# Keys and queries scaled by two engines, and stages of a fused transformer block moved: 1 core, Trainium2

## The chip, the cores and the metric

One core of one Trainium2 chip runs the whole kernel in one launch. The metric is device time in microseconds (us), the median of several executions. The engines are TensorE (PE, matrix products; PEld is its weight load), VectorE (DVE), ScalarE (ACT), GpSimd (POOL) and SyncE (SP, which here only issues DMAs). Each works through its own list of instructions in order and waits on semaphores.

## The reference

The input x is 32 sequences of 256 tokens with 128 channels. A block of large attention is followed by a block of small attention and experts:

```python
x = x + _layernorm(_L0_attn_ref(_layernorm(x), ...))
x = x + _layernorm(_L0_ffn_ref(_layernorm(x), ...))

# _L0_attn_ref: 16 heads of 64
q = x @ Wq; k = silu(conv4(x @ Wk)); v = silu(conv4(x @ Wv))
q = group_rmsnorm(q, qnw, 16); k = group_rmsnorm(k, knw, 16)
cum = cumsum(log_sigmoid(x @ Wf + bf))
attn = softmax(where(causal, q k^T * scale + cum_t - cum_s, -inf))
out = attn @ v
out = out / rms(out) * onw * silu(x @ Wg);  return out @ Wo

# _L0_ffn_ref: 16 heads of 8, then 4 experts, the best 2 of each token
h = _rms(x, n1_w); q = _rms(heads(wq)); k = _rms(heads(wk)); v = heads(wv)
x = x + softmax(causal(q k^T)) v @ wo.T      (channels 0 to 31 left alone)
xf = _rms(x, n2_w); wts = top-2 weights of softmax(xf @ gate_w.T)
return x + sum of wts[:, e] * expert_e(xf)   (channels 0 to 31 left alone)
```

## The kernel before

One sequence is one unit of work, and four blocks of work are in flight for different sequences at once, as a software pipeline: in each of the 35 segments block X works on a sequence two ahead (layer norm of x, transposition, gate logits and their logarithm, values), A on one ahead (the large attention), B on the present one (output's norm, small attention, routing, first SwiGLU steps) and E on the one behind (experts, end norm, store). A segment in the middle of the launch is called a period here. The order of the stages on each engine is written out by hand in the five `run(engine, ...)` lists (SP near line 530, GpSimd 697, ScalarE 905, VectorE 1383, TensorE 1766): each list is gone through once in a segment, and what one stage waits for blocks all behind it on its engine. Products in float32 precision are made of float16 pairs, so nearly every transposed or computed operand has a high part (ScalarE, `ACT.Copy` or `Gelu`) and a low part (VectorE, product minus high part).

The places that matter for the change, in order of time in a segment:

- TensorE projects q and k units of 512 columns (`q00`, `k00`, ...; lines 1437 to 1480), ScalarE takes the tanh (L733), VectorE completes the silu (L1079). GpSimd squares k (`square_k`, L604), VectorE sums squares (L1102). In between, the experts' layers (`e2a`, `e3a`, `e0`, `e2b`, `e3b`, `e2c`, L1685) run with their GELU on ScalarE (L870, L871) and their low part on VectorE (L1316). `swiglu_lo` (L1336) makes the low part of the fourth expert's hidden values.
- `root_qk` (L990 to L997 on `root_qk`) finds the inverse roots of all heads in ten small steps. `scale_qk` (L1121) multiplies keys and queries by them, in two halves of 8 heads, all on VectorE: each half is one instruction for k and one for q.
- Small attention: `turn_pads` (L1604) transposes padded keys and queries; `copy_first_k`, `copy_first_q` (L830, L836) and `copy_other_pads` (L840, L845) spread them, the queries in four row groups, on ScalarE. `scores_b` (L1615 to L1620), the exponential (L776) and `values_b` (L1639) follow for 8 pairs of heads.
- Between these pairs, TensorE transposes the scaled keys and queries of large attention in units of two pairs (`k_unit`, `q_unit`, L1498, 4 products each), ScalarE copies the high part (L756 for k, L762 for q), VectorE the low (L1129, L1133). They share two PSUM banks in turn with the pads, so a unit waits until its bank has been read. Units of k are then stacked by 24 DMAs on SP, units of q by 24 DMAs on GpSimd's queue (`stack_q`, L665 to L673), six for each unit.
- `stats_x` (L975, L980 on `mv_a`) takes mean and variance of x on VectorE; `rstd_a` (L592, L594 on `t_a`, `rs_a`) makes the inverse root on GpSimd, and stands ahead of `stack_q` in GpSimd's list.
- Large attention (`scores_a` L1521 to L1523, `exps` L773, `values_a` L1535 to L1537) starts when its first units are stacked. `route_weights` (L1282 to L1310) and `outputs_b` (L1245, L1247) stand on VectorE ahead of it; `turn_out` (L1435 on `ao`) needs the latter.
- At the end, GpSimd multiplies o by its root (`norm_o`, L627, two instructions), VectorE by the gates (`gate_o`, L1166) and takes the logarithm of the forget gates (`gates_log`, L1034 to L1046). TensorE sums the logarithms (`cumulate`, L1489, L1490) and transposes y (`turn_y`, L1566); then the next segment begins with `q00`.

```python
pe.wait_ge(k_normed.sem, seg.of(k_normed, units[-1] // 2 + 1))
pool.wait_ge(a_stats.sem, seg.of(a_stats, 4))
if p == 3:
    pe.wait_ge(*used(seg, "qpT"))
```

The first line holds a unit of k back until its half of the heads is scaled, the second is `rstd_a`'s wait, the last holds the fourth pair of small attention back until all queries are spread.

## Time and profile before

| what | us |
|---|---|
| median of 3 executions | 3315.12 |
| the three executions | 3311.33, 3315.12, 3322.44 |
| the profiled execution, its own time | 3317.48 |
| its span, first to last instruction | 3315.7 |
| mean granted TensorE clock in it | 0.94 of 2.4 GHz |

Rows of the page give the busy time of each engine. Rows of the timeline give the start in us from the span's start, the length in us, engine, line, operation, output<-inputs, count, and in brackets the idle time before it with what ended it. An instruction that waits for something inside the engine, not for a semaphore, is counted from its start, so such a wait shows as length.

### The profile page before, as it was taken

How to read it: one execution, taken by the hardware profiler on the slowest of the kernel's cores; microseconds unless marked ns; L12 is line 12 of the kernel's file. 1: busy time of each engine (PE TensorE's matmuls, PEld its weight loads, DVE VectorE, ACT ScalarE, POOL GpSimd, SP SyncE). 2: the span in 40 equal slices, each digit the busy share in tenths (PEclk: the TensorE clock that was granted, in tenths of full speed). 3: DMA queues.
4: the chain of work that ended last, by engine and by line, in shares of the span. 5: the costliest groups of instructions: out<-in, count | busy, mean ns of one | idle time of the engine just before them, and what ended most of it. 6: DMA issues, size and time to landing. Idle time of an engine off the chain costs nothing. (4 is left out here: it accounts for less than half of the span.)

```text
span 3315.7 us, 58722 instructions
## 1 busy us (share of the span) xinstructions
PE 2703.2 (82%) x21376; PEld 1814.5 (55%) x21376; DVE 2280.5 (69%) x6114; ACT 1633.7 (49%) x2944; POOL 1073.7 (32%) x1536
## 2 busy tenths in 40 slices
PE   0788888888888888888888888888888888888875
PEld 0455565555565555556565556555556555555653
DVE  5467767667776677776777766767767766777663
ACT  0245445555544555544555544555544555554443
POOL 2232333333233333233333323333323333323320
PEclk9799999999999999999999999999999999999987
DMA  3110111111011111011111101111101111101110
GB/s 109 43 43 16 34 45 41 45 45 38 14 43 45 41 45 43 14 37 45 41 45 45 32 18 45 42 44 45 37 14 44 45 41 45 43 23 28 43 41 4
DMA packets 125109, 128.35 MB, mean 39 GB/s; under 512 B 30484, under 2 KB 111768, under 8 KB 124568
## 3 DMA queue, kind: packets, MB, share of 16 engines
q1 hardware_dynamic: 100248, 74.22, 8.5%
q0 software_dynamic: 24576, 50.38, 6.0%
q8 instruction: 173, 2.83, 0.4%
q14 instruction: 112, 0.92, 0.1%
HBM read 18.85 MB, written 4.98 MB: 7 GB/s over the span
## 5 line engine op out<-in xcount | busy, mean ns | idle before, releaser
L773 ACT ACTIVATE probs<-scores 128x768 f32<-128x768 f32 x256 | 207.4, 810 | 326.7 <-PE scores L1523 326.7
L1521 PE MATMUL scores<-arena 128*128 128x256 f16 (+1 forms) x1024 | 249.2, 254 | 79.0 <-DMA arena<-o_sb 79.0
L1447 PE MATMUL work<-w_k,xh 128*128 128x512 f16 x1024 | 304.7, 379 | 0.0
L1639 PE MATMUL pv<-probs,vb 128*32 128x256 f32 (+1 forms) x2048 | 257.4, 380 | 46.9 <-ACT probs L776 46.8
L604 POOL TENSOR_TENSOR o_sb<-arena 128x512 f32<-128x512 f32 x128 | 132.9, 1038 | 484.4 <-DVE arena L1079 484.4
L733 ACT ACTIVATE tanh_a<-work 128x512 f32<-128x512 f32 x256 | 152.8, 597 | 267.7 <-PE work L1447 264.5
L592 POOL TENSOR_TENSOR t_a<-mv_a,eps_ln 128x2 f32<-128x2 f32 x32 | 16.6, 517 | 727.2 <-DVE mv_a L980 727.2
L1522 PE MATMUL scores<-q,k 70*128 70x256 f16 (+3 forms) x1024 | 238.2, 255 | 0.0
L1498 PE MATMUL work<-ident,arena 128*128 128x128 f32 x1024 | 180.9, 305 | 52.2 <-DVE arena L1129 39.1
L1079 DVE SCALAR_TENSOR_TENSOR arena<-tanh_a,work 128x512 f32<-128x512 f32 x256 | 172.7, 684 | 66.8 <-ACT tanh_a L733 64.8
L776 ACT ACTIVATE probs<-scores 128x768 f32<-128x768 f32 x256 | 203.9, 809 | 13.5 <-PE scores L1620 12.6
L1523 PE MATMUL scores<-mask,identb 128*128 128x128 bf16 x1024 | 208.5, 226 | 0.0
L1639 PEld LDWEIGHTS pv<-probs,vb 128*32 128x32 f32 x2048 | 110.6, 121 | 177.1 <-issue 138.9
L1536 PE MATMUL pv<-vs,probs 128*128 128x65 f32 x1024 | 199.7, 277 | 0.0
L1537 PE MATMUL pv<-vs,probs 128*128 128x65 f32 x1024 | 199.5, 277 | 0.0
L1535 PE MATMUL pv<-vs,probs 128*128 128x65 f32 x1024 | 198.3, 276 | 0.6 <-ACT probs L773 0.6
L620 POOL TENSOR_TENSOR arena<-o_sb 128x512 f32<-128x512 f32 (+1 forms) x96 | 127.3, 1326 | 206.4 <-DVE o_sb L1143 206.4
L1447 PE MATMUL work<-w_k,xl 128*128 128x512 f16 x512 | 194.0, 379 | 0.0
L1129 DVE TENSOR_TENSOR arena<-work,arena 128x512 f16<-128x512 f32 x128 | 87.9, 687 | 147.8 <-ACT arena L756 147.5
L1615 PE MATMUL scores<-qTb,kTb 128*128 128x512 f16 x256 | 109.6, 428 | 92.9 <-issue 53.2
L1498 PEld LDWEIGHTS work<-ident,arena 128*128 128x128 f32 x1024 | 118.8, 152 | 112.3 <-issue 100.1
L1133 DVE SCALAR_TENSOR_TENSOR o_sb<-work,w_col,o_sb 128x256 f16<-128x256 f32 x256 | 111.9, 478 | 85.4 <-ACT o_sb L762 84.8
(331 smaller groups left out, 7646.5 us busy)
## 6 DMA issues: line engine op xcount, KB each, us to landing
arena<-arena SPq DMA_DIRECT2D x512, 64.0 KB, 2.0
arena<-o_sb POOLq DMA_DIRECT2D x512, 64.0 KB, 2.3
k<-arena SPq DMA_DIRECT2D x256, 64.0 KB, 2.1
q<-o_sb POOLq DMA_DIRECT2D x256, 64.0 KB, 2.3
x_load<-in_L_attn_x SPq DMA_DIRECT2D x32, 128.0 KB, 2.1
x_keep<-in_L_attn_x SPq DMA_DIRECT2D x32, 128.0 KB, 2.1
out<-x_keep SPq DMA_DIRECT2D x32, 128.0 KB, 1.8
arena<-in_L_attn_kconv_w SPq DMA_DIRECT2D x1, 2048.0 KB
```

The lines of the kernel that those rows point to most:

```text
L773: act.activation(probs[slot][:], src, ACT.Exp).then_inc(scores_read[slot], 1)
L776: act.activation(probs[slot][:].rearrange("p i t -> p (i t)"), src, ACT.Exp)\
L1079: dve.scalar_tensor_tensor(out=dst, in0=th, scalar=1.0, in1=src, op0=ALU.add, op1=ALU.mult)\
L1447: last = pe.matmul(out_ap, lhs(a, j), rhs(b, j), start=start and n == 0, stop=stop and n == total - 1)
L1498: last = pe.transpose(bank[:, i * T + t * P:i * T + (t + 1) * P], src[:, t, c * P:(c + 1) * P], ident[:])
L1521: pe.matmul(dst, k1[:, i, p, keys], q1[:, i, p, toks], start=True, stop=False)
L1522: pe.matmul(dst, k2[rows[i], i, p, keys], q2[rows[i], i, p, toks], start=False, stop=False)
L1523: last = pe.matmul(score_banks[slot][:, i, cols.start:cols.start + P], identb[:], mask[:], start=False, stop=True)
L1535: pe.matmul(bank[:, 0, i, :], pr[:, 0:P], keys[0], start=True, stop=True)
L1536: pe.matmul(bank[:, 1, i, :], pr[:, P:T], keys[0], start=True, stop=False)
L1537: last = pe.matmul(bank[:, 1, i, :], pr[:, T:T + P], keys[1], start=False, stop=True)
L1639: last = pe.matmul(dst, vb[:, s, head, :], flat[:, s * 2 * T + i * width:s * 2 * T + (i + 1) * width], start=s == 0, stop=s == 1)
```

## The change

The second half of `scale_qk` moves from VectorE to GpSimd (`scale_others`), behind the same semaphore. VectorE takes the last two of four row groups of queries from ScalarE (`copy_other_q`), directly behind its half of the scaling. The statistics of x are taken behind that, ahead of the first split. On TensorE the units of k and q follow small attention's pairs one pair sooner. Layer `e2b` stands ahead of `q10`, `e3b` and `e2c` ahead of the pads; GELUs and low parts follow. `layernorm_b` stands ahead of the silu of k01; `swiglu_lo` moves from the end of the segment to the start of the next. The logarithm of the gates stands behind `gate_o` and one silu, and `cumulate` behind `turn_y`.

```diff
@@
+            def scale_others(seg):
+                wait_used(pool, seg, ["q10", "q11"])
+                pool.wait_ge(qk_scale.sem, seg.of(qk_scale, qk_scale.per))
+                hh = slice(8, 16)
+                for n, (x_t, done) in enumerate(((ks, k_normed), (qs, q_normed))):
+                    cols = x_t.rearrange("p t (h d) -> p t h d", d=DH)[:, :, hh, :]
+                    r = r_qk[:, n, :, hh].unsqueeze(3).broadcast_to([P, TT, H // 2, DH])
+                    pool.tensor_tensor(cols, cols, r, ALU.mult).then_inc(done[1].sem, 1)
@@
-                ("X", rstd_a), ("A", lambda s: stack_q(s, 0)),
+                ("A", scale_others), ("X", rstd_a), ("A", lambda s: stack_q(s, 0)),
@@
-                for r in range(4):
+                for r in range(2):
                     rows = slice(r * SLOT, (r + 1) * SLOT)
-                    last = act.activation(qTb[rows, 1:4, r, :], qturned[rows, 1:4], ACT.Copy)
...
+                    act.activation(qTb[rows, 1:4, r, :], qturned[rows, 1:4], ACT.Copy).then_inc(q_spread.sem, 1)
@@
-                project_q("q10"), gelu_of("e0", h0), project_q("q11"), gelu_of("e2b", h2b), gelu_of("e3b", h3b),
-                ("B", copy_first_k), ("B", copy_first_q), gelu_of("e2c", h2c), ("B", fetch_exp),
-                attend_b(0, 1), ("B", copy_other_pads), attend_b(2), turn("kT", k_turned, 0), attend_b(3), turn("qT", q_turned, 0), attend_b(4),
...
+                tanh_kg_of("k11"), project_q("q10"), gelu_of("e0", h0), project_q("q11"), gelu_of("e3b", h3b),
+                gelu_of("e2c", h2c), ("B", copy_first_k), ("B", copy_first_q), ("B", fetch_exp),
+                attend_b(0, 1), ("B", copy_other_pads), turn("kT", k_turned, 0), attend_b(2), turn("qT", q_turned, 0),
+                attend_b(3), turn("kT", k_turned, 1), attend_b(4), turn("qT", q_turned, 1), attend_b(5),
@@
+            def copy_other_q(seg):
+                bank, slot = filled(seg, "qpT")
+                qturned = bank[:].bitcast(F16).rearrange("p (j t) -> p j t", j=4)
+                for r, done in ((2, q_spread_dve.sem), (3, work_freed[slot])):
+                    rows = slice(r * SLOT, (r + 1) * SLOT)
+                    dve.wait_ge(q_spread.sem, seg.of(q_spread, 4 if r == 2 else 6))
+                    dve.tensor_copy(qTb[rows, 1:4, r, :], qturned[rows, 1:4]).then_inc(done, 1)
@@
-                ("A", lambda s: scale_qk(s, 0)), turn("kT", k_turned, 0), ("A", lambda s: scale_qk(s, 1)),
-                turn("qT", q_turned, 0), ("B", first_norm),
-                gelu_lo("e3b", h3b), turn("kT", k_turned, 1), turn("qT", q_turned, 1), ("X", stats_x),
-                gelu_lo("e2c", h2c), turn("kT", k_turned, 2), turn("qT", q_turned, 2),
+                ("A", lambda s: scale_qk(s, 0)), ("B", copy_other_q), ("X", stats_x), turn("kT", k_turned, 0),
+                turn("qT", q_turned, 0), ("B", first_norm), gelu_lo("e3b", h3b),
+                turn("kT", k_turned, 1), gelu_lo("e2c", h2c), turn("qT", q_turned, 1),
+                turn("kT", k_turned, 2), turn("qT", q_turned, 2),
...
-                silu_v(1), ("X", gates_log), ("A", gate_o), silu_v(2), silu_v(3), ("B", swiglu_lo), ("X", take_cum),
+                silu_v(1), ("A", gate_o), silu_v(2), ("X", gates_log), silu_v(3), ("X", take_cum),
@@
-                taps_of("k11", 1, 4), project_a("q10"), on_x("e0", up0), project_a("q11"),
-                deeper("e2b", l2, "e2a", h2a), deeper("e3b", e3u, "e3a", h3a), ("B", turn_pads),
-                deeper("e2c", l3, "e2b", h2b),
-                attend_b(0, 1, 2), k_unit(0), attend_b(3), q_unit(0), attend_b(4), k_unit(1), attend_b(5), q_unit(1),
+                deeper("e2b", l2, "e2a", h2a), taps_of("k11", 1, 4), project_a("q10"), on_x("e0", up0),
+                project_a("q11"), deeper("e3b", e3u, "e3a", h3a), deeper("e2c", l3, "e2b", h2b), ("B", turn_pads),
+                attend_b(0, 1), k_unit(0), attend_b(2), q_unit(0), attend_b(3), k_unit(1), attend_b(4), q_unit(1), attend_b(5),
...
-                project_v(3), ("X", cumulate), ("A", turn_y))
+                project_v(3), ("A", turn_y), ("X", cumulate))
```

VectorE from the end of the root of k and q to the second query unit's low part, before (`arena<-arena,root_qk` is the scaling, `arena<-work,arena` and `o_sb<-work,w_col,o_sb` the low parts of k and q):

```order
613 L997 SCALAR_TENSOR_TENSOR root_qk<-root_qk 128x64
614 L1121 TENSOR_TENSOR arena<-arena,root_qk 128x2x512 x2
615 L1129 TENSOR_TENSOR arena<-work,arena 128x512
616 L1121 TENSOR_TENSOR arena<-arena,root_qk 128x2x512 x2
617 L1133 SCALAR_TENSOR_TENSOR o_sb<-work,w_col,o_sb 128x256 x2
618 L1207 TENSOR_SCALAR flow_b<-x,mv_b,b 128x128 x2
619 L1316 TENSOR_TENSOR hid<-arena,hid 128x512
620 L1129 TENSOR_TENSOR arena<-work,arena 128x512
621 L1133 SCALAR_TENSOR_TENSOR o_sb<-work,w_col,o_sb 128x256 x2
622 L975 BN_STATS stats_a<-x_load 128x6 x2
```

The same stretch in the changed kernel:

```order
620 L1005 SCALAR_TENSOR_TENSOR root_qk<-root_qk 128x64
621 L1136 TENSOR_TENSOR arena<-arena,root_qk 128x2x512 x2
622 L1127 COPY qTb<-work 32x3x256 x2
623 L983 BN_STATS stats_a<-x_load 128x6 x2
624 L986 MEMSET mark 128x1
625 L988 BN_AGGR mv_a<-stats_a 128x2 x2
626 L1144 TENSOR_TENSOR arena<-work,arena 128x512
627 L1148 SCALAR_TENSOR_TENSOR o_sb<-work,w_col,o_sb 128x256 x2
```

The second pair of scalings is gone from VectorE, the two copies have come behind the first, and the statistics stand ahead of all low parts.

GpSimd's list from the last squares of k to the first query DMAs in the changed kernel (before, the row with `root_qk` was not there and the others stood in this order):

```order
166 L605 TENSOR_TENSOR o_sb<-arena 128x512
167 L619 TENSOR_TENSOR arena<-arena,root_qk 128x2x512 x2
168 L593 TENSOR_TENSOR t_a<-mv_a,eps_ln 128x2
169 L595 TENSOR_TENSOR rs_a<-t_a,mhalf 128x2
170 L675 DMA q<-o_sb 64x512
```

The two scalings stand between the squares and the inverse root of x, which the DMAs still follow.

TensorE at the seam of two segments in the changed kernel, from the last value product to the first of the next segment (`scores<-ident,arena` transposes y, `work<-tri,f` sums the logarithms; before, the `tri` rows stood first):

```order
1197 L1462 MATMUL pv<-w_v,xl 128x512
1198 L1581 MATMUL scores<-ident,arena 128x128 x16
1199 L1504 MATMUL work<-tri,f 16x256
1200 L1505 MATMUL work<-tri,f 16x128
1201 L1462 MATMUL pv<-w_q,xh 128x512 x2
```

The sum of the logarithms is now the last work ahead of `q00`, and `q00` stands behind its wait.

## Rows read from the trace of the kernel before

**Rows 1.** The page: span; busy us; a group (busy us, mean ns); DMAs (us to landing)
```profile
span 3315.7 us, 58722 instructions
...
PE 2703.2 (82%) x21376; PEld 1814.5 (55%) x21376; DVE 2280.5 (69%) x6114; ACT 1633.7 (49%) x2944; POOL 1073.7 (32%) x1536
...
L1079 DVE SCALAR_TENSOR_TENSOR arena<-tanh_a,work 128x512 f32<-128x512 f32 x256 | 172.7, 684 | 66.8 <-ACT tanh_a L733 64.8
...
arena<-o_sb POOLq DMA_DIRECT2D x512, 64.0 KB, 2.3
```
**Rows 2.** Instructions of line 840: length in ns (min/median/max), first and last start
```profile
L840 ACT ACTIVATE kTb<-work x32: 804/812/813, 218.4 to 3257.5; 128x768 f16<-128x768 f16 x32
```
**Rows 3.** Who waited for whom, whole launch: us in total, times, longest
```profile
PE scores L1521 <- DMA arena<-o_sb: 79.0, 31, 4.3
```
**Rows 4.** Timeline of ScalarE: copies of the other pads, two periods
```profile
1594.52 0.81 ACT L840 ACTIVATE kTb<-work 128x768 f16<-128x768 f16 x1
1595.21 3.26 ACT L845 ACTIVATE qTb<-work 32x768 f16<-32x768 f16 x4
...
1690.96 0.81 ACT L840 ACTIVATE kTb<-work 128x768 f16<-128x768 f16 x1
```
**Rows 5.** Timeline of VectorE in one period
```profile
1593.93 0.23 DVE L997 SCALAR_TENSOR_TENSOR root_qk<-root_qk 128x64 f32<-128x64 f32 x1
1594.26 2.36 DVE L1121 TENSOR_TENSOR arena<-arena,root_qk 128x1024 f32<-128x1024 f32 x2
...
1601.96 2.35 DVE L1121 TENSOR_TENSOR arena<-arena,root_qk 128x1024 f32<-128x1024 f32 x2
...
1608.46 0.47 DVE L975 BATCH_NORM_STATS2 stats_a<-x_load 128x6 f32<-128x128 f32 x2
...
1618.25 0.29 DVE L1247 TENSOR_TENSOR ao<-work,rden 128x128 f32<-128x128 f32 x1
...
1650.74 0.21 DVE L1034 TENSOR_SCALAR f<-f 128x32 f32<-128x32 f32 x1
```
**Rows 6.** Timeline of GpSimd in the same period
```profile
1609.30 0.55 POOL L592 TENSOR_TENSOR t_a<-mv_a,eps_ln 128x2 f32<-128x2 f32 x1 [23.61 <-DVE mv_a L980]
...
1610.58 0.62 POOL L665 DMA_DIRECT2D q<-o_sb  x1
...
1649.01 3.76 POOL L627 TENSOR_TENSOR arena<-o_sb,root_o 128x1024 f32<-128x1024 f32 x2 [3.14 <-DVE root_o L997]
```
**Rows 7.** Timeline of TensorE in the same period
```profile
1602.72 0.38 PE L1615 MATMUL scores<-qTb,kTb 128*128 128x512 f16 x1
...
1610.55 0.63 PE L1498 MATMUL work<-ident,arena 128*128 128x128 f32 x4 [1.05 <-DVE arena L1129]
...
1615.93 0.27 PE L1521 MATMUL scores<-arena 128*128 128x256 f16 x1 [2.08 <-DMA arena<-o_sb]
...
1619.93 0.39 PE L1435 MATMUL work<-ident,ao 128*128 128x128 f32 x2
```
**Rows 8.** Windows: length, busy us of each engine, granted clock, DMA share, GB/s
```profile
1515.90:1522.70 6.80, 6.10 (x37) 5.54 (x38) 2.44 (x12) 1.60 (x2) 6.04 (x13) 0.50 0.61 160
...
1594.40:1601.20 6.80, 5.20 (x27) 2.57 (x24) 2.22 (x2) 5.36 (x8) 0.00 (x0) 0.50 0.00 0
...
1613.80:1622.70 8.90, 6.82 (x103) 6.65 (x102) 4.18 (x20) 2.70 (x5) 8.90 (x18) 1.00 0.74 196
```
**Rows 9.** Instructions of line 1036: length in ns (min/median/max)
```profile
L1036 DVE TENSOR_TENSOR f<-f x32: 193/1448/1451, 104.1 to 3123.3; 128x32 f32<-128x32 f32 x32
```
**Rows 10.** Timeline of TensorE at the seam of two periods
```profile
1655.44 0.59 PE L1489 MATMUL work<-tri,f 128*16 128x256 f32 x2 [0.89 <-DVE f L1046]
...
1657.63 1.97 PE L1566 MATMUL scores<-ident,arena 128*128 128x128 f32 x16 [1.38 <-DVE arena L1166]
1659.43 0.59 PE L1447 MATMUL pv<-w_q,xh 128*128 128x512 f16 x2
```

More of the change, by code:

```diff
@@ L51 @@
 SPARE = [("A", "q00"), ("B", "attn_out"), ("E", "e2a"), ("B", "hT"), ("A", "q01"), ("B", "qkv0"), ("B", "qkv1"),
-         ("E", "e3a"), ("A", "q10"), ("E", "e0"), ("A", "q11"), ("E", "e2b"), ("X", "v10"), ("X", "v11")]
+         ("E", "e3a"), ("E", "e2b"), ("A", "q10"), ("E", "e0"), ("A", "q11"), ("X", "v10"), ("X", "v11")]
 ATTENTION = [("B", f"B{p}") for p in range(PAIRS)] + [("A", f"A{p}") for p in range(PAIRS)]
@@ L287, in build @@
         qk_scale = signal("qk_scale", "A", 2 + ROOT_STEPS)
-        k_normed = signal("k_normed", "A", 2)
-        q_normed = signal("q_normed", "A", 2)
+        k_normed = [signal(f"k_normed{i}", "A", 1) for i in range(2)]
+        q_normed = [signal(f"q_normed{i}", "A", 1) for i in range(2)]
         o_copied = signal("o_copied", "A", PAIRS)
@@ L320, in build @@
         q_hi, q_lo = signal("q_hi", "B", 2), signal("q_lo", "B", 1)
[L321 removed]
+        q_spread = signal("q_spread", "B", 6)
+        q_spread_dve = signal("q_spread_dve", "B", 1)
         k_spread = signal("k_spread", "B", 1)
@@ L536, in build @@
         V_UNITS = ["v00", "v01", "v10", "v11"]
-        LO_PARTS = ("e2a", "e3a", "e0", "e2b", "e3b", "e2c")
+        LO_PARTS = ("e2a", "e3a", "e2b", "e0", "e3b", "e2c")
         @block.gpsimd
@@ L860, in route @@
                 act.activation(ex[:], ls[:], ACT.Exp).then_inc(route_exp.sem, 1)
-            gelus = ("e2a", "e3a", "e0", "e2b", "e3b", "e2c")
+            gelus = ("e2a", "e3a", "e2b", "e0", "e3b", "e2c")
             def gelu(seg, name, dst):
@@ L1120, in scale_qk @@
                     r = r_qk[:, n, :, hh].unsqueeze(3).broadcast_to([P, TT, H // 2, DH])
-                    dve.tensor_tensor(cols, cols, r, ALU.mult).then_inc(done.sem, 1)
+                    dve.tensor_tensor(cols, cols, r, ALU.mult).then_inc(done[half].sem, 1)
             def split_turned(seg, name, dst, units):
@@ L1317, in lo_part @@
                                   dst[:, 0].rearrange("p c t -> p (c t)"), ALU.subtract).then_inc(hid_lo.sem, 1)
-            gelus = ("e2a", "e3a", "e0", "e2b", "e3b", "e2c")
+            gelus = ("e2a", "e3a", "e2b", "e0", "e3b", "e2c")
             def gelu_lo(name, dst):
@@ L1626, in values_b @@
                 if p == 0:
-                    wait_used(pe, seg, ["e0", "q11", "e2b"] if "E" in seg.offset and "A" in seg.offset
-                              else ["e0", "e2b"] if "E" in seg.offset else ["q10", "q11"])
+                    wait_used(pe, seg, ["e0", "q11"] if "E" in seg.offset and "A" in seg.offset
+                              else ["e2b", "e0"] if "E" in seg.offset else ["q10", "q11"])
                     pe.wait_ge(o_copied.sem, seg.at("B", o_copied, PAIRS))
```

32 lines of the change are left out of this document (14 added, 18 removed).

## The prediction

> **What bounds the kernel now.** The page first: TensorE is busy for 2703.2 of 3315.7 us, more than any other engine [rows 1]. The launch is a row of equal periods. The line that copies the other pads of the keys runs once in each, 32 times from 218.4 to 3257.5 us [rows 2], so a period has 3039.1 / 31 = 98.04 us, and what a period gains counts 31 times. TensorE has the most work, so its idle time and its slow time are what can be won, and I read the list of waits next and then one period (1566 to 1662 us) engine by engine.
>
> The waits show that TensorE stands still for 79.0 us in 31 periods, 2.55 in each, for the DMAs that stack the queries [rows 3].
>
> The timelines give the order of one period. ScalarE copies the other pads of the keys from 1594.52 and the four row groups of queries from 1595.21 to 1598.47, 3.26 us [rows 4]. VectorE ends the root at 1594.16, scales the first half in 2.36 us, then the second half from 1601.96 in 2.35, between its other work, and takes the statistics of x only at 1608.46 [rows 5]. GpSimd has waited 23.61 us for them at 1609.30, and issues its first query DMA at 1610.58 [rows 6], though TensorE had turned the first query unit by 1602.72 [rows 7]. That is why large attention starts at 1615.93, after 2.08 us of idle time [rows 7]. The windows show the clock: 0.50 (1.2 GHz) from 1594.4 to 1601.2, after TensorE's waits there, and in the period before also from 1515.9 to 1522.7, after the DMA wait, whereas the same place is at 1.00 (2.4 GHz) in the next period [rows 8].
>
> **The statistics early, and a query unit sooner.** stats_x moves ahead of the first split, to about 1600. GpSimd then has the rstd behind it when the first query unit is there, in all cases below before 1604. Its six DMAs take at most 0.62 us each to issue [rows 6] and 2.3 to land [rows 1], so all is there by 1610; TensorE reaches large attention at 1611 or later. The wait goes: +2.55 us a period. Between the two lies the wait of 1.05 us before 1610.55 [rows 7], for VectorE to free a bank; without 2.35 us of scaling between its splits VectorE frees banks sooner: +1.05 (the other end is 0, if the moved splits are no sooner). SP's 24 key DMAs start with the first key unit, some 4 us sooner, and are not waited for.
>
> **GpSimd scales half: the costly part.** Both engines wait for the last step of the same root. I have no row of this pair, so I take the nearest: a GpSimd product with a broadcast factor of this size takes 3.76 / 2 = 1.88 us, two of them in a row [rows 6]; VectorE's takes 1.22 [rows 5]. May they run side by side? The product on line 1036 (two inputs in SBUF, as in the scaling) takes 0.193 us alone, but 1.448 as its median [rows 9]: it starts at about 1651.4 and stays until GpSimd's product of 1649.01 to 1652.77 has ended. So they exclude each other, and four products need 2 x 1.22 + 2 x 1.88 = 6.2 us in turn, where VectorE alone had 4.7. The Trainium skill says the same in "SBUF — State Buffer", section "SBUF: two separate sides": the pair of ports that VectorE shares with GpSimd is an exclusive lock, held for the whole instruction, against a VectorE operation with two SBUF inputs too. By that the trace agrees, and it speaks against this change; without it the sum would be that of the first rival.
>
> The root ends about 0.6 us sooner, at 1593.6, since one split (e2b) has moved from behind the pads to a wait ahead of them. The first half of the queries is then ready at 1593.6 + 1.22 + 1.88 + 1.22 = 1597.9 if VectorE comes first and they alternate, and at 1599.8 if GpSimd does. Which one comes first no row shows: VectorE began 0.10 us after its root [rows 5]. Behind it on VectorE stand the two copies moved from ScalarE. ScalarE's took 0.8 us each [rows 4]; I take 0.85, between half of ScalarE's (0.4) and one and a half times it (1.2). TensorE waits for them, as the bank of the first query unit is theirs. So it starts the fourth group of scores, with both first units turned, at 1600.1 or 1602.0. Before, it started the fifth at 1602.72 [rows 7]; the fourth group and its values cost 1.2 us at full clock, so it stood where the new one does at 1601.5. That is +1.4 or -0.5; I take the middle, **+0.4**.
>
> Meanwhile TensorE idles longer, about 2.5 us in front of the first query unit. If the low clock of [rows 8] then lasts one more stretch of about 3.4 us (half of the 6.8 shown), this costs 1.7; I take half, -0.8 (ends 0 and -1.7).
>
> **Small attention sooner.** The experts' last GELU now stands before the first copies, so the table load and first exponential are about 1 us sooner; the third scores still wait for ScalarE's pads, but what decides is the root and its lock: nothing. That h is ready a little sooner is given back by e2b, which, moved forward, waits for ScalarE's copies of qkv: nothing. The last part of SwiGLU, one VectorE product of 512 columns (a silu of that size takes 0.68 us [rows 1]), goes to where VectorE waits for TensorE's output product; were that cover gone it would cost 0.7.
>
> **Behind attention.** VectorE's routing weights and outputs_b end at 1618.54 [rows 5], TensorE needed them at 1619.93 [rows 7]. TensorE comes about 4 us sooner, VectorE 2 to 3: a new wait, -0.3 (ends 0 and -0.6).
>
> **The logarithm late.** At the end of a period TensorE waits 0.89 and 1.38 us for logarithm and product, and starts the next period at 1659.43 [rows 10]. Now the product comes first. It has two SBUF inputs, so it waits for GpSimd until 1652.77, and with two pieces of the size of the scaling's (1.22 each) y is ready at 1655.2, not just ahead of 1657.63. TensorE turns y until 1657.1. But the logarithm now follows one silu (0.68), and takes 3.2 us: from 1650.74 [rows 5] to 1655.3, less the 1.25 of its blocked step. It ends at 1659.0. TensorE idles 2.0 us in one piece, and the next period starts at 1659.98: -0.55 (ends -0.9 and, were the product not blocked, +0.6).
>
> **The clock elsewhere.** The period without low clock after the DMA wait had 1690.96 - 1594.52 = 96.4 us [rows 4], the mean is 98.04 [rows 2]. Without the wait this is worth up to 1.6, but 2.0 us idle at the end invites the same: +0.4 (ends 0 and 0.8).
>
> **The sum.** 0.4 + 1.05 + 2.55 + 0.4 - 0.8 - 0.3 - 0.55 = 2.75 us a period, times 31 = 85. The profiled execution took 3317.48, so **3232 us**. The median of the three runs shown is 3315.12, 0.07% below it. With VectorE first and no longer low clock: 1.4 + 1.05 + 2.55 + 0.8 - 0.3 - 0.55 = 4.95, 3164 us.
>
> **Rivals.**
> 1. The two engines scale side by side. Then the first half is ready at 1596.0, the copies at 1597.7, the fourth scores start at 1598.3: +3.2, no longer low clock, but more wait for outputs_b (-0.6). 3.2 + 1.05 + 2.55 + 0.8 - 0.6 - 0.55 = 6.45, 3117 us. For it speaks only that this form was never seen together; against it rows 9. Chance 0.08.
> 2. Slower, by TensorE's clock. The idle time ahead of the first query unit (2.5 us) and ahead of the sum of logarithms (2.0 us) is each as long as the DMA wait of 2.08 us that it replaces, and after such a wait the clock was at 1.2 GHz for 6.8 us [rows 8]. With GpSimd first, the rest is worth -0.5 + 1.05 + 2.55 - 0.3 - 0.55 = 2.25. Each us at the low level costs half a us of dense work, so it decides from 4.5 us more of it in a period. With 6.8 more in each: 2.25 - 3.4 = -1.15, 3353 us. Against it: before, waits of 2 us did not always bring it. Chance 0.13.
> 3. VectorE becomes the bound between root and outputs_b: the lock (1.5 us more than its own scaling had been in all) and the copies (1.7) eat what it gave away (2.35). Then outputs_b moves by some 1.5, and the DMA wait only turns into one for VectorE: 1.5 - 0.55 - 0.8 = 0.15, 3313 us, no change. Chance 0.08.
>
> **The numbers.** Forecast 0.64, rival 1 0.08, rival 2 0.13, rival 3 0.08; 0.07 for a smaller gain of the same kind. Under 0.3% (10 us) a measurement of this kernel tells nothing. Faster: 0.64 + 0.08 + 0.07 = 0.79; the same 0.08; slower 0.13. The range, 3155 to 3310 us, holds the forecast with the bounds of its terms and the smaller gains, and leaves out rival 1, rival 2 and most of rival 3's upper half.
>
> **What would show it.** In the profile after: no wait of TensorE's first large scores for DMAs; GpSimd's wait for the statistics gone, its first query DMA just after the first query unit; the scaling lines at more than 1.22 and 1.88 us, one of them at 3 us or so, as they wait for each other; TensorE idle 2 to 3 us ahead of the first query unit; a wait of about 2 us for the logarithm in place of 0.89 and 1.38. The prediction is wrong if scaling lines keep their lengths, if the mean clock falls under 0.93, or if a wait for outputs_b of over 1 us a period takes the place of the DMA wait.

## The result, and the profile after

The changed kernel took 3153.11 us (median; 3149.02 to 3156.87), the kernel before 3316.4 beside it: a ratio of 0.9507 [0.9484, 0.953]. The gain is 163 us where 85 was forecast. The sign was right; the size was missed, and the time lies 2 us below the low end of the range. The profiled execution took 3149.39 us.

The page of the changed kernel, with the scaling on GpSimd; then VectorE's part of the scaling and its new copies, from the groups by shape; then the line that copies the keys' pads once a period:

```profile
span 3147.7 us, 58786 instructions
...
PE 2657.4 (84%) x21376; PEld 1781.1 (57%) x21376; DVE 2317.4 (74%) x6114; ACT 1577.8 (50%) x2880; POOL 1271.7 (40%) x1600
...
L619 POOL TENSOR_TENSOR arena<-arena,root_qk 128x1024 f32<-128x1024 f32 x64 | 185.2, 2912 | 246.2 <-DVE root_qk L1005 246.2
```
```profile
L1136 DVE TENSOR_TENSOR arena<-arena,root_qk 128x1024 f32<-128x1024 f32 x64 | 130.1, 2075 | 3.4
...
L1127 DVE COPY qTb<-work 32x768 f16<-32x768 f16 x64 | 35.8, 560 | 9.5 <-ACT qTb L855 4.6 <-ACT qTb L846 3.0
```
```profile
L850 ACT ACTIVATE kTb<-work x32: 805/818/819, 212.2 to 3089.9; 128x768 f16<-128x768 f16 x32
```

A period now has (3089.9 - 212.2) / 31 = 92.83 us, against 98.04 [rows 2]: 5.2 less, which times 31 is 161, nearly the whole gain. VectorE's instruction is longer than its work: 2.08 us in the mean, against 2.36 / 2 before [rows 5], and GpSimd's has 2.91 us.

The list of waits has no row for the DMAs of the queries any more [rows 3]. TensorE's largest waits in the repeated part are now:

```profile
PE scores L1630 <- ACT kTb L840: 65.3, 31, 2.1
...
PE work L1504 <- DVE f L1054: 61.3, 32, 2.2
...
PE pv L1654 <- ACT probs L786: 49.3, 31, 1.7
...
PE scores L1581 <- DVE arena L1181: 26.9, 32, 11.5
...
PE work L1513 <- DVE arena L1136: 21.1, 33, 7.4
...
PE work L1513 <- DVE qTb L1127: 20.7, 31, 2.1
...
PE work L1450 <- DVE ao L1262: 16.7, 31, 0.8
```

ScalarE's first copies of the pads (L840), the logarithm (L1054) and the exponential of small attention (L786) lead. The two rows of L1513 are the wait for the first scaled keys and for the bank that VectorE's two copies free; L1450 is the new wait for `outputs_b`. Now one period, whose first product stands at 1480.88. First VectorE and GpSimd around the scaling:

```profile
1511.62 0.23 DVE L1005 SCALAR_TENSOR_TENSOR root_qk<-root_qk 128x64 f32<-128x64 f32 x1
1511.95 4.07 DVE L1136 TENSOR_TENSOR arena<-arena,root_qk 128x1024 f32<-128x1024 f32 x2
1516.04 1.15 DVE L1127 COPY qTb<-work 32x768 f16<-32x768 f16 x2
1517.23 0.49 DVE L983 BATCH_NORM_STATS2 stats_a<-x_load 128x6 f32<-128x128 f32 x2
```
```profile
1511.99 5.79 POOL L619 TENSOR_TENSOR arena<-arena,root_qk 128x1024 f32<-128x1024 f32 x2 [7.79 <-DVE root_qk L1005]
1518.08 0.20 POOL L593 TENSOR_TENSOR t_a<-mv_a,eps_ln 128x2 f32<-128x2 f32 x1 [0.31 <-DVE mv_a L988]
...
1519.14 0.62 POOL L675 DMA_DIRECT2D q<-o_sb  x1
```

Both engines are released by the same step of the root, VectorE 0.04 us ahead, and it comes first in all 32 sequences. From there to 1517.78 the four products take 5.8 us. The keys' first product is the only VectorE one of normal length: its 64 lengths on L1136 run from 1.22 to 2.93 us, so the queries' product waited about 1.7 us. In GpSimd's 2.91 us, about 1.2 is wait and 1.7 is work. The two engines take turns. Behind it, GpSimd's wait for the statistics has shrunk from 23.61 us [rows 6] to 0.31. Its first query DMA stands 1.8 us behind the start of the first query unit, on TensorE's timeline of the same period:

```profile
1508.21 0.38 PE L1630 MATMUL scores<-qTb,kTb 128*128 128x512 f16 x1 [2.12 <-ACT kTb L840]
...
1511.39 1.50 PE L1654 MATMUL pv<-probs,vb 128*32 128x256 f32 x8 [1.53 <-ACT probs L786]
...
1513.23 1.11 PE L1513 MATMUL work<-ident,arena 128*128 128x128 f32 x4 [0.34 <-DVE arena L1136]
1517.34 0.63 PE L1513 MATMUL work<-ident,arena 128*128 128x128 f32 x4 [0.73 <-DVE qTb L1127]
1517.81 0.38 PE L1630 MATMUL scores<-qTb,kTb 128*128 128x512 f16 x1
...
1527.59 0.63 PE L1513 MATMUL work<-ident,arena 128*128 128x128 f32 x4 [0.25 <-DVE o_sb L1148]
1528.92 0.28 PE L1536 MATMUL scores<-arena 128*128 128x256 f16 x1
1533.62 0.41 PE L1450 MATMUL work<-ident,ao 128*128 128x128 f32 x2 [0.52 <-DVE ao L1262]
...
1568.74 1.97 PE L1581 MATMUL scores<-ident,arena 128*128 128x128 f32 x16 [0.48 <-DVE arena L1181]
1572.62 0.59 PE L1504 MATMUL work<-tri,f 128*16 128x256 f32 x2 [1.91 <-DVE f L1054]
```

TensorE waits 0.34 us for the keys and 0.73 for VectorE's copies, where 2.5 us idle had been forecast. Its fourth scores start at 1517.81, 36.9 us into the period. The bank wait is 0.25 instead of 1.05, the large scores wait for nothing, turn_out waits 0.52, and the end of the period has one wait of 1.91 for the logarithm and 0.48 for y. The windows of two periods, the second at a seam (columns as in [rows 8]):

```profile
1509.40:1516.20 6.80, 4.93 (x23) 2.16 (x22) 6.39 (x14) 5.99 (x9) 4.21 (x2) 0.50 0.01 2
1516.20:1530.00 13.80, 12.82 (x116) 8.16 (x113) 9.93 (x26) 9.66 (x19) 11.94 (x22) 1.00 0.63 163
```
```profile
1666.40:1669.80 3.40, 3.40 (x10) 1.22 (x8) 3.30 (x6) 1.08 (x2) 0.00 (x0) 0.50 0.00 0
```

The stretch at 1.2 GHz around small attention is still 6.8 us, no longer; here it begins 28.5 us into the period, in the one of [rows 8] it began at 31.4. The one behind the DMA wait is gone: before it followed in 12 of the 27 middle periods. At the seam 3.4 us at 1.2 GHz follow in 6 of them, as here behind the wait of 1.91; the rest have none.

### The profile page after: what moved, and what is told of

The parts are those of the page before. It is cut to its first block and busy times, and to the rows that moved or that the text cites. A ratio compares the mean times of both kernels' runs of the same rounds, so it can differ in the third digit from the quotient of the medians.

```text
span 3147.7 us, 58786 instructions
## 1 busy us (share of the span) xinstructions
PE 2657.4 (84%) x21376; PEld 1781.1 (57%) x21376; DVE 2317.4 (74%) x6114; ACT 1577.8 (50%) x2880; POOL 1271.7 (40%) x1600
## 5 line engine op out<-in xcount | busy, mean ns | idle before, releaser
L605 POOL TENSOR_TENSOR o_sb<-arena 128x512 f32<-128x512 f32 x128 | 156.0, 1219 | 511.2 <-DVE arena L1087 511.2
L1462 PE MATMUL work<-w_k,xh 128*128 128x512 f16 x1024 | 313.5, 389 | 0.0
L619 POOL TENSOR_TENSOR arena<-arena,root_qk 128x1024 f32<-128x1024 f32 x64 | 185.2, 2912 | 246.2 <-DVE root_qk L1005 246.2
L1536 PE MATMUL scores<-arena 128*128 128x256 f16 (+1 forms) x1024 | 239.9, 246 | 0.0
L1537 PE MATMUL scores<-q,k 70*128 70x256 f16 (+3 forms) x1024 | 227.0, 246 | 0.0
L1513 PE MATMUL work<-ident,arena 128*128 128x128 f32 x1024 | 176.7, 305 | 52.7 <-DVE arena L1136 21.1
L786 ACT ACTIVATE probs<-scores 128x768 f32<-128x768 f32 x256 | 204.4, 811 | 21.7 <-PE scores L1635 21.1
L1538 PE MATMUL scores<-mask,identb 128*128 128x128 bf16 x1024 | 199.3, 219 | 0.0
L1513 PEld LDWEIGHTS work<-ident,arena 128*128 128x128 f32 x1024 | 119.5, 152 | 111.5 <-issue 75.6
L772 ACT ACTIVATE o_sb<-work,w_col 128x256 f16<-128x256 f32 x256 | 107.3, 470 | 113.4 <-PE work L1513 113.4
```

Source lines behind the costliest of these rows:

```text
L619: pool.tensor_tensor(cols, cols, r, ALU.mult).then_inc(done[1].sem, 1)
L786: act.activation(probs[slot][:].rearrange("p i t -> p (i t)"), src, ACT.Exp)\
L1462: last = pe.matmul(out_ap, lhs(a, j), rhs(b, j), start=start and n == 0, stop=stop and n == total - 1)
L1513: last = pe.transpose(bank[:, i * T + t * P:i * T + (t + 1) * P], src[:, t, c * P:(c + 1) * P], ident[:])
L1536: pe.matmul(dst, k1[:, i, p, keys], q1[:, i, p, toks], start=True, stop=False)
L1537: pe.matmul(dst, k2[rows[i], i, p, keys], q2[rows[i], i, p, toks], start=False, stop=False)
```

## The experiments

Each part below has an edit, the expectation on record and what was measured. The table shows where a period gains: places as medians over the 27 middle periods, in us from the period's first product (`q00`), and how many of these have a slow stretch at their seam. All places are starts, only the last value product is given by its end. The columns are named as the experiments are (e1 to e12).

| place | before | e1 | e10 | e11 | e12 | after | e3 | e5 | e6 | e8 |
|---|---|---|---|---|---|---|---|---|---|---|
| first k unit | 36.51 | 36.51 | 32.54 | 32.34 | 32.35 | 32.35 | 32.35 | 32.35 | 35.94 | 32.35 |
| first q unit | 39.86 | 38.84 | 36.50 | 35.34 | 35.94 | 36.47 | 35.94 | 35.94 | 39.12 | 36.46 |
| first large scores | 54.04 | 49.80 | 48.47 | 47.29 | 47.70 | 48.05 | 47.67 | 47.69 | 49.55 | 48.94 |
| turn_out | 58.06 | 54.50 | 53.18 | 51.99 | 52.41 | 52.76 | 52.37 | 52.39 | 54.37 | 53.64 |
| last value product | 92.67 | 89.14 | 87.82 | 86.63 | 87.04 | 87.40 | 87.02 | 87.03 | 89.01 | 88.27 |
| next q00, median | 97.56 | 95.57 | 93.12 | 91.85 | 92.15 | 92.50 | 92.13 | 92.13 | 94.11 | 93.37 |
| next q00, mean | 98.16 | 95.58 | 93.04 | 92.15 | 92.24 | 92.92 | 92.11 | 92.08 | 93.87 | 93.42 |
| periods with 3.4 us at 1.2 GHz at the seam | 6 | 26 | 2 | 10 | 1 | 6 | 0 | 0 | 0 | 5 |

**The statistics early, alone** (on the kernel before):

```diff
-                ("A", lambda s: scale_qk(s, 0)), turn("kT", k_turned, 0), ("A", lambda s: scale_qk(s, 1)),
+                ("A", lambda s: scale_qk(s, 0)), ("X", stats_x), turn("kT", k_turned, 0), ("A", lambda s: scale_qk(s, 1)),
...
-                gelu_lo("e3b", h3b), turn("kT", k_turned, 1), turn("qT", q_turned, 1), ("X", stats_x),
+                gelu_lo("e3b", h3b), turn("kT", k_turned, 1), turn("qT", q_turned, 1),
```

> The kernel before with one stage moved alone: the statistics of x directly behind VectorE's first half of the scaling. Theory 1 (the gain comes from GpSimd no longer holding the query DMAs back): the wait of large attention's first scores for DMAs falls from 79 us to under 15, the low clock behind it goes with it, 2.5 to 3.4 us a period, 3210 to 3240 us. Theory 2 (the gain comes from the units that stand a pair sooner and fill TensorE's idle time): the DMA wait only turns into another wait, 3290 to 3320 us.

3231.3 us, ratio 0.9748 [0.9723, 0.9773]: 85 us from four words in a list. The DMA wait is gone, and two other waits of TensorE moved with it (lists of waits: before; then e1, e1):

```profile
PE work L1498 <- DVE arena L1129: 39.1, 50, 1.2
...
PE work L1498 <- DVE arena L1129: 19.0, 32, 0.6
...
PE work L1435 <- DVE ao L1247: 16.3, 31, 0.8
```

The wait for a bank that VectorE has to free is halved, though VectorE still scales everything, and the wait for `outputs_b` is there with this edit alone (1.3 us in the kernel before). Large scores come 4.24 us sooner; of that 1.99 is left at the median period's end. The seam took much of the rest. Its timeline, and the window of `turn_y`:

```profile
1512.84 0.59 PE L1489 MATMUL work<-tri,f 128*16 128x256 f32 x2 [0.88 <-DVE f L1046]
...
1515.03 3.53 PE L1566 MATMUL scores<-ident,arena 128*128 128x128 f32 x16 [1.38 <-DVE arena L1166]
```
```profile
1514.90:1518.30 3.40, 3.27 (x16) 3.27 (x17) 2.40 (x6) 1.02 (x1) 0.00 (x0) 0.50 0.00 0
```

The waits of 0.88 and 1.38 are those of [rows 10], but 3.4 us at 1.2 GHz follow, in 26 of 27 periods instead of 6: turning y takes 3.53 us instead of 1.97. So this edit frees more than it shows, and something that moves the seam can bring that back.

**GpSimd scales the second half, alone** (on the kernel before, with `scale_others` as in the change and `scale_qk(s, 1)` gone from VectorE):

```diff
-                ("X", rstd_a), ("A", lambda s: stack_q(s, 0)),
+                ("A", scale_others), ("X", rstd_a), ("A", lambda s: stack_q(s, 0)),
```

> The kernel before with GpSimd scaling the second half, alone. The scaling lines take longer than 1.22 and 1.88 us as they exclude each other, VectorE has 2.35 us less between its splits. Theory 1: the statistics stand behind the second units as before, so the wait for DMAs stays at 50 to 79 us, 3280 to 3320 us. Theory 2 says the same here, 3280 to 3320; a rival, that VectorE's load is what bounds this stretch, says 2 us a period or more, under 3255 us.

3321.56 us, ratio 1.0022 [1.0003, 1.004]: no gain at all, if anything a loss. Its groups have the same row for GpSimd as the changed kernel:

```profile
L618 POOL TENSOR_TENSOR arena<-arena,root_qk 128x1024 f32<-128x1024 f32 x64 | 185.1, 2912 | 270.2 <-DVE root_qk L1006 270.2
```

Side by side it would be 1.9; 2.91 shows the turns. The bank wait stays as it was, though VectorE no longer scales between its low parts:

```profile
PE work L1507 <- DVE arena L1138: 37.0, 33, 1.2
```

**VectorE scales all, in the changed kernel:**

```diff
-                ("A", scale_others), ("X", rstd_a), ("A", lambda s: stack_q(s, 0)),
+                ("X", rstd_a), ("A", lambda s: stack_q(s, 0)),
...
-                ("A", lambda s: scale_qk(s, 0)), ("B", copy_other_q), ("X", stats_x), turn("kT", k_turned, 0),
-                turn("qT", q_turned, 0), ("B", first_norm), gelu_lo("e3b", h3b),
+                ("A", lambda s: scale_qk(s, 0)), ("B", copy_other_q), ("X", stats_x), turn("kT", k_turned, 0),
+                ("A", lambda s: scale_qk(s, 1)), turn("qT", q_turned, 0), ("B", first_norm), gelu_lo("e3b", h3b),
```

> The changed kernel with the second half of the scaling back on VectorE, ahead of the second unit's low part. The first half is free of GpSimd, so the first scalings take 2.44 us together and not 4.1, the first query unit comes about 0.7 us sooner, but VectorE scales 2.4 us more between the splits. Theory 1 (GpSimd's help is worth little, what it takes off VectorE the exclusion gives back): 3135 to 3175 us. Rival (VectorE's relief is a main part of the gain): over 3190 us.

3125.32 us, ratio 0.943 [0.9401, 0.9459]: 28 us faster than the changed kernel, and 10 us below the range that was expected. VectorE's rows by shape, and its bank wait from the list of waits:

```profile
L1136 DVE TENSOR_TENSOR arena<-arena,root_qk 128x1024 f32<-128x1024 f32 x128 | 150.7, 1219 | 3.7 <-DVE root_qk L1005 0.5
...
PE work L1513 <- DVE o_sb L1148: 12.7, 35, 2.0
```

Twice as many products, 1.22 us each. VectorE is in its scaling for 150.7 us instead of 130.1 and does twice the work in them. The bank wait is 12.7 us, where the changed kernel has 10.6.

**The logarithm early again, in the changed kernel:**

```diff
-                silu_v(1), ("A", gate_o), silu_v(2), ("X", gates_log), silu_v(3), ("X", take_cum),
+                silu_v(1), ("X", gates_log), ("A", gate_o), silu_v(2), silu_v(3), ("X", take_cum),
...
-                project_v(3), ("A", turn_y), ("X", cumulate))
+                project_v(3), ("X", cumulate), ("A", turn_y))
```

> The changed kernel with the end of the segment as before: logarithm ahead of the gates' product, sum of logarithms ahead of y. By the prediction's term it gains 0.55 us a period, 3136 us. By the timelines after, in which the time from the last value product to the next segment is 5.11 us against 5.12 before, it is even: 3145 to 3162 us, with two waits of 0.9 and 1.4 us in place of 1.9 us.

3133.85 us, ratio 0.9452 [0.9428, 0.9477]: 19 us faster. From the last value product to the next period a median of 92.26 - 87.38 = 4.88 us, in the changed kernel 92.50 - 87.40 = 5.10. That is 0.22 us, 7 in 31 periods. The other 12 agree with the clock: none of the 27 periods is slow at the seam, against 6.

**An order for the two engines:** GpSimd may start only when VectorE's half is done.

```diff
                 pool.wait_ge(qk_scale.sem, seg.of(qk_scale, qk_scale.per))
+                pool.wait_ge(q_normed[0].sem, seg.of(q_normed[0], 1))
```

> The changed kernel with one wait more: GpSimd starts its half of the scaling when VectorE has ended its own. If the exclusion of the two engines is what the split costs: VectorE's two take 2.44 us, GpSimd's 1.9 each, the first query unit comes 1.6 us sooner on VectorE, TensorE's wait ahead of it (0.7 us) goes, 3120 to 3135 us, like the kernel in which VectorE scales all (3125). If GpSimd's load as such or VectorE's second half is what counts: 3150 us or more.

3119.77 us, ratio 0.941 [0.9385, 0.9435]: 33 us faster for a wait added. The timeline of both engines and TensorE, in order of time:

```profile
1495.55 2.36 DVE L1137 TENSOR_TENSOR arena<-arena,root_qk 128x1024 f32<-128x1024 f32 x2
...
1497.94 1.15 DVE L1128 COPY qTb<-work 32x768 f16<-32x768 f16 x2
...
1498.08 3.76 POOL L620 TENSOR_TENSOR arena<-arena,root_qk 128x1024 f32<-128x1024 f32 x2 [10.29 <-DVE arena L1137]
1500.42 0.57 PEld L1514 LDWEIGHTS work<-ident,arena 128*128 128x128 f32 x4 [0.38 <-issue]
1500.42 0.80 PE L1514 MATMUL work<-ident,arena 128*128 128x128 f32 x4
```

VectorE's half takes 2.36 us instead of 4.07, and GpSimd's products 1.88 each. The two copies take 1.15 us beside GpSimd's product, as in the changed kernel. The first q unit, at 1500.42, waits for nobody on VectorE.

**The units a pair later, in the changed kernel** (as before the change, on TensorE and ScalarE):

```diff
-                attend_b(0, 1), k_unit(0), attend_b(2), q_unit(0), attend_b(3), k_unit(1), attend_b(4), q_unit(1), attend_b(5),
+                attend_b(0, 1, 2), k_unit(0), attend_b(3), q_unit(0), attend_b(4), k_unit(1), attend_b(5), q_unit(1),
```

> The changed kernel with the units of keys and queries in TensorE's and ScalarE's lists where they were, one pair later; all else as changed. Theory 1 (the statistics gave about 85 us as they did alone, and the units' place is worth the rest): 1.5 to 2.5 us a period lost, 3200 to 3235 us. Rival (the gain beyond the statistics is the two copies that VectorE took over): under 3175 us.

3180.25 us, ratio 0.9591 [0.9567, 0.9616]: 27 us of loss, between the two ranges that were expected: the units' place is worth less in the changed kernel than the first theory had it, and more than its rival. The first k unit is at 35.94 instead of 32.35, and the hole it had filled shows on TensorE, with 10.2 us at 1.2 GHz around it in 20 periods instead of 6.8 (timeline, then window):

```profile
1526.66 0.59 PE L1629 MATMUL scores<-qTb,kTb 128*128 128x512 f16 x1 [2.11 <-ACT kTb L840]
...
1529.85 1.50 PE L1653 MATMUL pv<-probs,vb 128*32 128x256 f32 x8 [0.89 <-ACT probs L786]
...
1532.69 0.58 PE L1629 MATMUL scores<-qTb,kTb 128*128 128x512 f16 x1 [1.35 <-issue]
```
```profile
1526.30:1536.50 10.20, 7.59 (x33) 3.68 (x34) 9.65 (x22) 7.06 (x12) 5.79 (x2) 0.50 0.00 0
```

**ScalarE makes all four copies, in the changed kernel:**

```diff
-                for r in range(2):
+                for r in range(4):
...
-                ("A", lambda s: scale_qk(s, 0)), ("B", copy_other_q), ("X", stats_x), turn("kT", k_turned, 0),
+                ("A", lambda s: scale_qk(s, 0)), ("X", stats_x), turn("kT", k_turned, 0),
```

> The changed kernel with all four copies of the other queries on ScalarE again. ScalarE has 1.6 us more ahead of the first key unit's high part, VectorE 1.15 less ahead of the statistics. TensorE waited 0.73 us for VectorE's copies ahead of the first query unit; ScalarE's would end about when VectorE's do. Theory 1: 3140 to 3170 us. Rival of the run before: over 3190 us.

3123.14 us, ratio 0.9423 [0.9396, 0.945]: 30 us faster. This lies below both ranges that were expected: the copies cost the changed kernel as much as the split scaling does. They are cheap in themselves (0.56 us on VectorE against 0.80 on ScalarE), but they stand behind the blocked product, and TensorE waits for their bank. With them back on ScalarE the first q unit is where e3 and e5 have it.

**The pads ahead of e2c again, in the changed kernel** (TensorE; ScalarE's GELU likewise):

```diff
-                project_a("q11"), deeper("e3b", e3u, "e3a", h3a), deeper("e2c", l3, "e2b", h2b), ("B", turn_pads),
+                project_a("q11"), deeper("e3b", e3u, "e3a", h3a), ("B", turn_pads), deeper("e2c", l3, "e2b", h2b),
```

> The changed kernel with the pads' transposition ahead of e2c on TensorE and the first copies ahead of e2c's GELU on ScalarE, as before. The first scores come 0.4 us sooner, the first exponential up to 1 us later; what decides the place of the second scores is the root and ScalarE's pads. If the front is worth nothing, as the prediction costed it: 3145 to 3162 us. If a part of the gain that the statistics and the units leave open comes from the front: 3170 us or more.

3164.18 us, ratio 0.9536 [0.9509, 0.9562]: 11 us slower by the medians, between the range for "nothing" (up to 3162) and the one for a part of the gain (from 3170). The intervals of this run and of the changed kernel overlap, and two of its five executions (3156 and 3158) lie in the first range, so a loss is likely but hardly clear of noise. The first scores come at 26.36 instead of 27.33, the first units where they were; the large scores come 0.89 later. The stretch at 1.2 GHz begins later, behind 30 us in 26 periods, and is 3.4 us long in 13 of them; in most of the others it reaches past the first query unit. Whether the clock is the cause of the 0.89 was not tried.

**VectorE scales all and the logarithm early:** the edits of e3 and e4 together.

> The changed kernel with both halves of the scaling on VectorE and the end of the segment as before. If the two gains (28 and 19 us against the changed kernel) add up: 3104 to 3112 us. If they share a cause (the clock, or VectorE's load at the seam): 3115 to 3125 us.

3125.45 us, ratio 0.9431 [0.9407, 0.9455]. The gains of 28 and 19 don't add: together they give 28. Here 13 of 27 periods have 3.4 us at 1.2 GHz at the seam; e3 and e4 alone have none.

**The two moves alone, on the kernel before:** the statistics early (e1), and the units a pair sooner on TensorE and ScalarE (e6's edit, forwards).

> The kernel before with two moves alone: statistics of x early (3231 us alone) and the units of keys and queries one pair sooner. VectorE scales all, ScalarE copies all, front and seam as before. Theory 1 (these two are the gain, the split of the scaling costs): 3120 to 3170 us. Rival (the front, the copies or the split carry what is beyond the statistics): 3190 to 3225 us.

3154.88 us, ratio 0.9509 [0.9485, 0.9533]. The whole gain of the change is here, without its front, its split of the scaling, its copies or its late logarithm. TensorE around the first k unit, in the period that starts at 1476.73:

```profile
1507.80 0.84 PE L1640 MATMUL pv<-probs,vb 128*32 128x256 f32 x8 [1.51 <-ACT probs L776]
1509.26 0.66 PE L1499 MATMUL work<-ident,arena 128*128 128x128 f32 x4 [0.62 <-DVE arena L1122]
1510.64 0.58 PE L1616 MATMUL scores<-qTb,kTb 128*128 128x512 f16 x1 [0.72 <-issue]
```

And the same place in the kernel before, timeline of TensorE:

```profile
1596.92 0.58 PE L1615 MATMUL scores<-qTb,kTb 128*128 128x512 f16 x1 [1.60 <-issue]
...
1599.50 1.12 PE L1498 MATMUL work<-ident,arena 128*128 128x128 f32 x4
```

The unit now stands in the idle time ahead of the third scores, which wait for ScalarE to spread the queries and come as before, 33.92 us into the median period. Here it is done at full clock in 0.66 us, and 0.72 us of the hole is left, where there were 1.60. That is so in 5 of the 27 periods; in the other 22 the unit takes 1.11 us at 1.2 GHz, as it mostly did before behind the third scores, and some 0.27 of the hole is left. So the gain is the hole, not a faster unit. The first large scores move up by 1.33 us against e1, and the last value product by 1.32. At the seam another 1.1 us comes back, as 2 periods instead of 26 have the slow stretch: of the 76 us against e1, some 41 are the place and 35 the seam.

**All moves, without the three that take work elsewhere or late:** the changed kernel with the edits of e3, e7 and e4 (VectorE scales all, ScalarE copies all, logarithm early); and the same with the logarithm late.

> The changed kernel without its three costly parts: VectorE scales all, ScalarE copies all, logarithm and sum as before; what is left of the change are the moves of statistics, units, e2b, pads and layernorm_b. Theory 1: at least as good as each of the three undone alone (3120 to 3134), 3095 to 3120 us. Rival (the low clock at the seam comes with a faster first half, as when two were undone): 3120 to 3135 us. Its distance to the run with two moves alone is what the front is worth.

> The same with the logarithm left late as in the changed kernel. If the copies on VectorE cost only because they stood behind the blocked scaling, undoing them adds nothing to VectorE scaling all (3125): 3118 to 3128 us. If they cost by themselves: under 3110 us.

3122.3 us, ratio 0.9418 [0.9391, 0.9446], and 3121.78, 0.9413 [0.9389, 0.9437]. Against e10, the front (e2b, e3b and e2c, pads, `layernorm_b`, `swiglu_lo`) is worth 33 us. The early logarithm has the shorter median period, 91.85 against 92.15, but 10 slow seams against 1, and the times are equal: what it wins at full clock the clock takes back. The two also differ far from the seam: the stretch at 1.2 GHz around small attention begins at 27.8 us in e11 and at 29.5 in e12 (medians), and so the first q unit starts at 35.34 or 35.94 with the same work ahead of it. E12 and e3 differ only in who makes the copies, and agree within 4 us.

## Why the prediction was wrong

The runs make a chain from the kernel before to the changed one (what a step is worth may differ in another order, and the kernel before had medians of 3316 to 3320 us beside them, so each step is good to about 3 us):

| step | median, us | change |
|---|---|---|
| before | 3316.4 | |
| statistics early (e1) | 3231.3 | -85 |
| units a pair sooner (e10) | 3154.9 | -76 |
| the front (e11) | 3122.3 | -33 |
| scaling split, copies on VectorE, late logarithm (after) | 3153.1 | +31 |

Against the terms of the sum, in us a period (the measured ones from the table of places, rows and waits; the sum by the means of the 27 periods, and the clock elsewhere is what it leaves):

| term | forecast | measured |
|---|---|---|
| TensorE at the fourth scores | +0.4 | +1.6 |
| longer low clock around small attention | -0.8 | 0 |
| the bank wait | +1.05 | +0.8 |
| the DMA wait | +2.55 | +2.55 |
| outputs_b | -0.3 | -0.5 |
| the late logarithm | -0.55 | -0.2 at full clock, 0.62 when undone alone |
| the clock elsewhere | +0.4 | about +1.0, what is left |
| sum | 2.75 | 5.24 |

**The step that failed** is "That is +1.4 or -0.5; I take the middle, **+0.4**". In the period that the prediction read, which starts at 1563.00, its 1601.5 is 38.5 us into the period. The new fourth scores are at 36.93: +1.6, a little beyond the better end. VectorE comes first, and it does so in the trace each time; the middle of the two orders was a case that does not exist. Of what lies between 1.4 and 1.6, the two copies gave 0.55 (1.15 us and not 1.7), and VectorE's half took some back, ready at 35.1 us and not at 34.9. (By the medians of the 27 periods the term is 40.36 - 1.2 - 36.93 = +2.2, and only 0.4 is left for the clock elsewhere: in the kernel before, the stretch at 1.2 GHz falls on the fourth scores in many periods, and in the one read it did so less.)

Where this comes from, the runs show by the same place. With the statistics early alone the fifth scores start at 39.34, which makes 38.1 by the prediction's 1.2 for a group. The units' earlier place brings the fourth scores to 37.35 (e10), 0.8 sooner, with the scaling untouched; the front brings them to 36.59 (e12, with the logarithm late as in the changed kernel), another 0.8; the split and the copies give 0.3 back. (With the logarithm early as well, e11, they are at 35.84; this is the place of the stretch at 1.2 GHz, as said there.) The text reckoned from root and lock only, and gave the earlier place no term of its own: TensorE's hole ahead of the third scores was in the trace before, and was not read as room for a unit.

**The second step** that failed is the low clock: "TensorE idles longer, about 2.5 us in front of the first query unit", and so -0.8. The idle time there is 0.34 and 0.73 us, and the stretch keeps its 6.8 us. **The third** is the clock elsewhere, forecast at +0.4 with 0.8 as its upper end, and about 1.0. Most of it is the stretch behind the DMA wait: in the 12 periods that had it, TensorE took 5.3 to 6.9 us from the first large scores to turn_out, 4.0 in the others, which is 0.7 us in the mean of the 27. Together these three steps are 1.2 + 0.8 + 0.6 = 2.6 us a period, 81 us; the other terms give 0.1 back, and the gain was missed by 78.

The case that the text itself works out beside its forecast, VectorE first and no longer low clock, 4.95 us and 3164 us, is the one that came, 11 us from the measured time. In part that is luck, as two of its terms were right in size and not in reason: the bank wait and the late logarithm, below.

**The front costed at nothing** was wrong too, by 33 us (e10 to e11), most of which the fourth scores' term above already holds; up to 11 of them go with the pads and first copies (e8). Which of e2b, `layernorm_b` and `swiglu_lo` holds the rest was not tried singly. That "what decides is the root and its lock" holds in the changed kernel alone: with split and copies gone and all else as changed (e12) the first q unit is at 35.94, with them at 36.47.

**What held.** The DMA wait: it went with the statistics alone (e1). That e1 gave 85 us where 2.55 + 0.4 had been 91 is partly luck: e1 also halved the bank wait, brought the wait for outputs_b, and lost time at the seam. The lock: GpSimd's and VectorE's lengths, their turns, and that the split is a cost, by e3, e5 and e2. Rival 1, side by side, is out. What the Trainium skill states in "SBUF — State Buffer", section "SBUF: two separate sides", a lock held for a whole instruction, is what the alternation shows, 2.93 us for a product of 1.22. The new wait for outputs_b was forecast at 0.3, with ends 0 and 0.6, and is 0.52. Rival 2 (slower by the clock) did not come: the changed kernel has 313 us at 1.2 GHz, the kernel before 402. Rival 3 is out, as outputs_b costs 0.5 and not 1.5.

**What came for another reason.** The bank wait was to go because VectorE no longer scales between its low parts. With that alone (e2) it stays at 37.0 us of 39.1; with the statistics moved and all the scaling in place (e1) it is 19.0; and with all the scaling back in the changed kernel (e3) it is 12.7 against 10.6. So the banks came free with the statistics moved from between the low parts, and a little more with the units' order (15.3 in e10) and the front (12.3 in e12), not with the split. The late logarithm was forecast as a loss of 0.55 with a wait of 2.0. The wait is 1.91, but it costs 0.2 at full clock. That undoing it alone gives 0.62 a period is the clock in that kernel: undone in e3 and in e12 it gives nothing (e9, e11).

**Two terms that the text had not joined.** e3, e5 and e7 each take 28 to 33 us from the changed kernel, and the two that were joined (e3 and e7, in e12) do not add up: all bring the first q unit from 36.47 to 35.94. The chain before it is root, lock, copies, bank, and each of the three edits takes it off TensorE's path. What they reach is not the limit of TensorE's work alone, though: it is also where the stretch at 1.2 GHz lies. In the first of the 27 periods of e5 it begins at 27.3 us, the unit stands at 35.12 and the period takes 91.17 us. It then begins a little later in each, and from 29.2 on the unit stays at about 35.94 and the period at about 92.1; e3, e7 and e12 settle at the same length. In e9 and e11 it begins sooner in most periods, and the unit is at 35.4 and 35.3.

**A better version.** The changed kernel with GpSimd made to wait for VectorE's half is the fastest, 3119.8 us, 0.941 [0.9385, 0.9435] of the kernel before. e12, e11, e7, e3 and e9 (3122 to 3125) can't be told from it.

**Open.** Why the chip grants 1.2 GHz at the seam in 26 periods of e1, 13 of e9, 10 of e11 and none or one of e3, e4, e5, e6, e7 and e12. The waits there are 0.9 and 1.4 us in e1, e9 and e11, and the same in e4, which has no slow seam; 0.5 and 1.9 us come with a slow seam in 6 periods of the changed kernel, and in none of e3. Neither the length of the waits nor the order of logarithm and y tells these apart.

## What to carry to other kernels

Before pricing a move of a stage, list the idle time of the bounding engine in the place that the stage moves to: here a ready unit of 1.1 us, put into a hole of 1.6, brought what follows 1.3 us forward (e10 against e1). When two engines share a resource in turn, decide which comes first and make the short one wait for nobody: the unordered split was worth less than one engine doing all, and one wait repaired it (e5 against e3 and the changed kernel). When a term has two exclusive cases, predict one of them; a mean of both is a time that no run will show. And when a wait goes, ask each edit alone which of them took it: the forecast's size can be right for the wrong reason.

## What the runs showed of the hardware that was not expected

- **A wait made the program faster.** With GpSimd held back until VectorE's half was done, VectorE's two products took 2.36 us instead of 4.07 and the launch 33 us less. Released together, VectorE started 0.04 us before GpSimd and then had to wait 1.7 us between its two instructions for the engine that was waiting.
- **VectorE's copies of 32 x 768 float16 from PSUM** take 0.56 us, ScalarE's 0.80, and ran beside GpSimd's product without delay: 0.56 in the changed kernel and in e3, where GpSimd scales nothing.
- **The same waits, another clock.** Turning y took 3.53 us in e1 and 1.97 in e4: a stretch of 3.4 us at 1.2 GHz came in 26 of 27 periods or in none, by edits that left the waits of the seam as they were (e1 and e4). Small gains measured one at a time (19 and 28 us) then did not add.
- **Side effects of moving a low part.** In the changed kernel, VectorE's low part of e2b takes 1.56 us beside GpSimd's `norm_b`, though all 160 of this shape took 0.66 to 0.69 in the kernel before (timelines of both engines after, and the instructions of the line before):

```profile
1500.91 1.56 DVE L1331 TENSOR_TENSOR hid<-arena,hid 128x512 f16<-128x512 f32 x1
```
```profile
1500.81 1.12 POOL L667 TENSOR_TENSOR flow_b<-flow_b,root_b 128x512 f32<-128x512 f32 x1 [2.34 <-DVE root_b L1005]
```
```profile
L1316 DVE TENSOR_TENSOR hid<-arena,hid x160: 657/678/693, 295.8 to 3301.6; 128x512 f16<-128x512 f32 x160
```
